# Three additions behind the last gather of a group, in place of one behind each of four gathers

## The edit

The three passes with additions made four to a group, one behind each gather. Now they make three, one after another, behind the fourth gather of a group. The counts that they wait for are changed to match.

```diff
             if pause is not None:
-                pool.wait_ge(paused, j * G + (g + 1))
-                nc.gpsimd.tensor_tensor(pause, pause, pause, ALU.add).then_inc(paused, 1)
+                if g == G - 1:
+                    for part in range(G - 1):
+                        pool.wait_ge(paused, j * (G - 1) + (part + 1))
+                        nc.gpsimd.tensor_tensor(pause, pause, pause, ALU.add).then_inc(paused, 1)
             if g == G - 2 and known(j, 1):
                 pool.wait_ge(rows_in[(k - 1) % SLOTS], it * 64 + (64 if k else 0))
                 pool.sem_inc(rows_ready, 1)
```

## The computation

```python
score = jnp.einsum('ehd,ehd->eh', K[src], Q[dst]) / np.sqrt(D_HEAD).astype(np.float32)
s = jnp.exp(jnp.clip(score, -5.0, 5.0))[:, :, None]
wV = jax.ops.segment_sum(V[src] * s, dst, num_segments=N)
z = jax.ops.segment_sum(s, dst, num_segments=N)
```

## Baseline

| | |
|---|---|
| time, median of 3 executions (lowest to highest) | 10683.68 us (10681.9 to 10729.57) |
| the profiled execution: own time, span | 10697.7 us, 10695.9 us |
| GpSimd, busy in the span | 8013.2 us (75%) |
| TensorE, VectorE, ScalarE busy | 63%, 49%, 24% |
| first to last start of a gather, layer 0 (with additions) | 536.0 to 2940.2 us |
| layer 1 (with additions) | 3117.8 to 5566.3 us |
| layer 2 (without) | 5771.3 to 8013.5 us |
| layer 3 (with additions) | 8179.3 to 10578.7 us |

### One profiled run, no edit

The page is one execution under the profiler, slowest core; times in us unless marked ns, Lnnn a source line. Parts: engine busy times, 40 slices in busy tenths (PEclk is TensorE's granted clock), DMA queues, the critical chain, the costliest instruction groups (busy, mean ns, idle before and its releaser), DMA issues. The chain is left out here.

```text
span 10695.9 us, 165052 instructions
## 1 busy us (share of the span) xinstructions
PE 6685.4 (63%) x38290; PEld 5317.0 (50%) x38291; DVE 5214.2 (49%) x13802; ACT 2514.5 (24%) x6808; POOL 8013.2 (75%) x11114
## 2 busy tenths in 40 slices
PE   4967777777756676676663333333337777777776
PEld 3656566656534555555553322222234555555554
DVE  4266666666665555565553111111114555555555
ACT  1333333333343343343333000000002111111111
POOL 0188888888848888888875666666663888888884
PEclk9966676677765555555556655665566666666667
DMA  3322222222211111111111111111112222222222
GB/s 112 148 88 88 88 87 88 87 88 87 87 47 46 45 46 45 45 46 46 43 46 40 47 47 46 47 46 47 47 45 65 87 87 86 87 87 86 87 87 63
DMA packets 379652, 731.26 MB, mean 68 GB/s; under 512 B 169770, under 2 KB 219233, under 8 KB 373126
## 3 DMA queue, kind: packets, MB, share of 16 engines
q0 software_dynamic: 251264, 621.88, 20.1%
q1 hardware_dynamic: 100762, 97.56, 2.7%
q10 hardware_dynamic: 27500, 10.39, 0.4%
HBM read 652.50 MB, written 76.88 MB: 68 GB/s over the span
## 5 line engine op out<-in xcount | busy, mean ns | idle before, releaser
L465 POOL DMA_INDIRECT edges_rows<-conv_rows,edges_idx_r x1568 | 1539.2, 982 | 766.8 <-issue 412.9
L465 POOL DMA_INDIRECT edges_rows<-gat_rows,edges_idx_r x1568 | 1573.3, 1003 | 316.6 <-issue 258.2
L465 POOL DMA_INDIRECT edges_rows<-kv_typed,edges_idx_r x1568 | 1603.1, 1022 | 264.8 <-issue 260.0
L465 POOL DMA_INDIRECT edges_rows<-kv_rows,edges_idx_r x1568 | 1526.0, 973 | 269.5 <-issue 265.7
L1022 PE MATMUL edges_ps_sum<-edges_rows,edges_pick 128*128 x3520 | 754.6, 352 | 1513.9 <-issue 1405.6
L472 POOL TENSOR_TENSOR edges_pause<-edges_pause 128x56 f32<-128x56 f32 x4704 | 1606.5, 342 | 109.5 <-issue 20.1
L629 PE MATMUL edges_ps_sum<-edges_wv,edges_pick 128*128 128x132 f32 x7040 | 1674.7, 410 | 17.7 <-issue 10.6
L629 PEld LDWEIGHTS edges_ps_sum<-edges_wv,edges_pick 128*128 128x128 f32 x7040 | 1431.4, 298 | 254.1 <-issue 245.2
L1022 PEld LDWEIGHTS edges_ps_sum<-edges_rows,edges_pick 128*128 128x128 f32 x3520 | 641.1, 255 | 1627.3 <-issue 1626.0
L1120 PE MATMUL edges_ps_q<-q,edges_pick_t 128*128 x3520 | 756.8, 382 | 671.0 <-DVE edges_prod L1184 653.9
L1120 PEld LDWEIGHTS edges_ps_q<-q,edges_pick_t 128*128 128x128 f32 x3520 | 653.7, 278 | 775.6 <-issue 775.2
(11 more groups left out here) (345 smaller groups left out, 10932.3 us busy)
## 6 DMA issues: line engine op xcount, KB each, us to landing
kv_typed<-l0pre_out SPq DMA_DIRECT2D x49, 1024.0 KB
edges_rows<-kv_typed,edges_idx_r POOLq DMA_INDIRECT x1568
edges_rows<-gat_rows,edges_idx_r POOLq DMA_INDIRECT x1568
edges_rows<-conv_rows,edges_idx_r POOLq DMA_INDIRECT x1568
edges_rows<-kv_rows,edges_idx_r POOLq DMA_INDIRECT x1568
edges_feat_r<-visit_features ACTq DMA_DIRECT2D x660, 10.0 KB
kv_rows<-l3pre_kv SPq DMA_DIRECT2D x7, 896.0 KB
edges_flag_r<-visit_flags ACTq DMA_DIRECT2D x220, 16.0 KB
```

Source lines behind the costliest of these rows:

```text
L465: pool.indirect_dma_start(rows[:, k, g * width:(g + 1) * width], None, table, bass.IndirectOffsetOnAxis(ap=idx_r[:, k, g:g + 1], axis=0)). ...
```

## Timing with the edit

New time over old: 1.0762, so slower.

The changed kernel took 11506.97 us (median of 8 executions, 11502.71 to 11512.7), and the kernel before took 10689.02 us in the 8 executions beside it (10663.09 to 10729.57). The ratio is 1.0762, with a 95% interval of 1.0746 to 1.0778: 818 us slower.

What follows compares the result with a forecast made beforehand. GpSimd was taken to bound the passes with additions: a group grows 0.19 us, less 0.05 of disturbance, so 0.14 us in 1176 groups, some 165 us, rounded down a little to 10830 us, 8 in 10 between 10690 and 10980.

Steps and rivals of the forecast that it cites:

- What GpSimd spends on a group is what the pass takes: Passes with additions: GpSimd's gathers, additions and idle time fill layer 0's whole stretch, about 2404 us; 1176 such groups.
- An addition is not worth its length: Between GpSimd's gathers: a step takes 1.43 us with an addition, 1.25 without; issue is 0.30 behind a gather, 0.16 behind an addition.
- the sign: Whole kernel: slower, as an undisturbed group goes from 5.72 to about 5.91 us; slower by over 0.5% had chance 0.68.
- Three additions of 0.29 us and two gaps of some 0.07 us between them: Behind a group's fourth gather: 3 x 0.29 us plus two gaps, each estimated between 0.03 and 0.16, say 0.07 us.
- What lifts an addition from 0.29 to 0.342 us: GpSimd's additions: the disturbance that lengthens one falls away once per group, -0.05 us, leaving 0.14 us more per group.
- 0.16 us of issue behind the last addition: Before the next group's first gather: 0.16 us of issue, part of the fourth step's 2.02 us plus two gaps.
- The other side, 10520 us: Gathers behind gathers with only 0.16 us issue: group 5.63 us less 0.05, kernel near 10520; faster by over 0.5%: 0.15.

## Review

### Why the direction was right and the size was not

The prediction was 10830 us with a range of 10690 to 10980, and 0.68 for slower. It came out slower, but at 11507 us, 677 us beyond it and outside of the range.

**Main cause.** GpSimd sets the pace of the three passes with additions, and in these the idle time before its gathers grew from 0.72 to 1.76 us per group of four, 1221 us in 1176 groups. The change bought only 517 us less of additions for it and paid 95 us for gaps between them. About a third of the added idle time comes from the order alone: three of four gathers now stand behind a gather, with 0.30 us idle before them, and no longer behind an addition, with 0.16. The other two thirds come because each of the three additions waits for the one before it. As long as the third one waits, GpSimd's instruction stream doesn't reach what stands behind it, and the next gather starts only 0.75 us after the last of its preparing instructions. With single additions that preparation was mostly done while a gather of almost a microsecond ran, and 0.16 us were left to see. Two experiments show it. With the same three additions at the same point of the stream, but on three tiles and so not waiting for each other, the gap fell from 0.68 to 0.16 us, the issue time before gathers in the three passes from 2041 to 1215 us (it is 784 with single additions), and the kernel from 11503.28 to 11097.83 us. With the chain kept and only the wait for the next slot moved ahead of it, the gap fell to 0.44 us and the idle time before gathers from 2072 to 1827 us.

The steps of the prediction, one by one:

- *What GpSimd spends on a group is what the pass takes.* Right: the sum of GpSimd's changes, 831 us, is the 829 us by which the three passes grew, and layer 2, without additions, took 2242.2 us before and 2242.4 after.
- *An addition is not worth its length, since it stands partly in issue time that a gather needs anyway.* Right: 1.43 us from gather to gather with an addition and 1.25 us without. Three gathers behind gathers now start 1.25 us apart, with 0.30 us idle, as in the pass without additions. This step carries the sign: by an estimate from the measured lengths, a group with 0.16 us behind its chain would take 3.75 + 0.96 + 0.02 + 1.01 + 0.16 = 5.90 us, still more than the 5.72 before.
- *Three additions of 0.29 us and two gaps of some 0.07 us between them.* Right in the sum, 1.01 us: the trace has 0.28 to 0.29 us for an addition and 0.08 us for a gap.
- *What lifts an addition from 0.29 to 0.342 us, 0.05 us, falls away once in a group.* Right only on average: the mean fell from 342 to 309 ns, but in layer 0 it rose from 322 to 354 ns, while it fell to 288 and 284 ns in layers 1 and 3. Single additions took 0.28 to 0.86 us in the changed kernel; what lengthens them stays open. The Trainium skill, "SBUF — State Buffer", section "SBUF: two separate sides", says that a GpSimd instruction and a VectorE instruction in a two-port mode, or one with two inputs in SBUF when the GpSimd instruction reads SBUF, exclude each other at a shared pair of ports for the whole instruction. Additions that are sometimes longer would fit that; no run here isolated it.
- *0.16 us of issue behind the last addition.* This is the step that failed. 0.16 us was read behind a single addition with a gather ahead of it, and was used behind a chain of three. There it measured 0.68 to 0.71 us in most groups and 0.44 to 0.47 where no slot is waited for. In one group of seven, in which a table load stands behind the first gather, 1.33 us (mean of layer 0) stood before the second gather in place of 0.30. Mean over all groups of layer 0: 0.64 us before the first and 0.49 before the second gather. The forecast had 1.06 us of idle time before the gathers of a group and 1.76 were measured: 0.70 x 1176 = 823 us. Of these, 94 us had been there before already (0.72 us in a group where the sum had the clean 0.64). The additions and the gaps between them gave 81 us more back than forecast (422 in place of 0.29 x 1176 = 341), and the gathers took 32 us more. 823 - 94 - 81 + 32 = 680 us, which is the miss of 677 us but for rounding.
- *The other side, 10520 us, if a gather behind a gather had 0.16 us of issue.* It did not; it had 0.30.

The Trainium skill, "Perfetto Trace Analysis", section "GPSIMD Engine Instruction", says that an instruction waits for its semaphores in a wait queue, and that the sequencer can take up the next one once it has pushed it there. If that held for three waiting additions one after another, the preparation behind them would have been hidden, and the gap would have stayed at 0.16 us. The trace doesn't agree for a chain of three: the next instruction comes only when the third addition no longer waits, and the gap is 0.68 us against 0.16 without the chain. The measurement decides. The same page of the Trainium skill calls the durations of GpSimd's instructions unreliable and advises to go by the spacing of starts; that has been done here, 6.42 us from first gather to first gather of an undisturbed group.

**What the prediction didn't see at all** has no part in the 818 us but bounds the better versions that were tried. When GpSimd's groups get shorter, it waits for free slots. With one addition removed and none moved, which should have made the kernel faster, it took 5.1% longer than the kernel before beside it, with 1467 us of waits for slots; this was measured on one occasion only, when the kernel before took 11081 us. The kernel with the three independent additions was 4.8% above the kernel before on that occasion, with 1259 us of such waits, and 4.0% on the other, with 710 us. Halving TensorE's sums by target brought these to 492 us and the time down by 197 us, so TensorE has a part in it. What in the consumers gets slower when gathers follow more densely stays open. Neither is it known why the kernel before took 11081 us on one occasion and 10678 us on another. The ratio of 1.076 is from runs in which the kernel before took about 10690 us; on the slower occasion the changed kernel wasn't measured, and its ratio there is not known.

### What to carry to other kernels

A gap of "issue" belongs to the place where it was read: before it is used elsewhere, look at whether the engine's last running instruction is long enough to cover the preparation of the next, and whether waits between dependent instructions keep the stream from getting there. If idle work must stand between DMA issues on GpSimd, let the pieces be independent of each other, or put the waits and register loads of the next transfer ahead of them. And where one engine may bound a pass by a small margin only, work taken off it may be worth nothing or less: with a quarter of the additions gone and none moved, the kernel here took 5% longer.

### What the runs showed of the hardware

- A chain of three dependent additions on GpSimd (each 0.28 to 0.29 us) took 1.01 us, three independent ones 0.75 us. Behind the chain the indirect DMA started 0.75 to 0.78 us after the last instruction that the sequencer handled for it, in over 300 of the 391 groups of each of the three passes, in the changed kernel and in the one with the wait for the slot moved ahead.
- Back-to-back indirect DMA starts cost 1.25 us each (0.95 and 0.30 idle), and an addition between two of them adds only 0.18 us.
- In some passes many semaphore updates of TensorE came more than 1 us after the modelled end of the matmul that raises them. By a count of the recorded updates in layer 0: about half of them in the kernel before, 7% in the changed one and rather more than half in the one with independent additions. In layer 3 it was 7%, 1% and over half. Some updates are missing from the records, and the ends are modelled, so this may be work of TensorE that the records don't show rather than a late update. The rows were there in time: the last recorded landing of a group came 2.5 to 2.8 us (medians, layers 0 and 3) after its fourth gather's start in all of these kernels. The granted clock doesn't explain it either: 0.67 against 0.66 in layer 0 and 0.50 in both in layer 1 (stretches from 536 to 2940 and from 3520 to 6000 us), the kernel with independent additions against the changed one. The cause stays open.
